# Waiting for the preceding coefficient operation in the relational layers

## The edit

Every coefficient operation but the first now waits until the semaphore that these operations count up themselves stands at the number of those before it, which means that the preceding one has completed. The operations, their order and their buffers are the same.

```diff
                         n = l * ET + i
                         if n >= CSL:
                             v.wait_ge(e_used, n - CSL + 1)
+                        if n >= 1:
+                            v.wait_ge(e_coef, n)
                         v.scalar_tensor_tensor(
                             coefs[:, n % CSL, :, :], iota_n[:, 0:WL].unsqueeze(1).broadcast_to([P, B, WL]),
                             rel_l[:, i:i + 1], coef_l[l][:, i, :].unsqueeze(2).broadcast_to([P, B, WL]),
```

## What the kernel has to compute

```python
def _rgcn_layer(x, edge_index, edge_type, edge_attr, basis, att, root, bias):
    weight = jnp.einsum('rb,bio->rio', att, basis)        # 16 types from 8 bases
    H = jnp.einsum('ni,rio->nro', x, weight)
    src = jnp.concatenate([edge_index[0], loop])
    dst = jnp.concatenate([edge_index[1], loop])
    ...
    msg = H[src, et] * ea[:, None]
    summ = jax.ops.segment_sum(msg, dst, num_segments=n)
    cnt = jax.ops.segment_sum(jnp.ones_like(ea), dst, num_segments=n)
    agg = summ / cnt[:, None]
    return agg + x @ root + bias
...
h = relu(_layer_norm(h + _rgcn_layer(h, ...), g, b))      # twice
```

## Where the time went without the edit

| | before |
|---|---|
| time, median of 3 | 2427.0 us |
| profiled execution, its own time | 2427.46 us |
| its span in the profile | 2425.6 us |
| PE busy | 1835.2 us (76%) |
| DVE busy | 1084.8 us (45%) |
| POOL busy | 1288.5 us (53%) |
| first and last coefficient operation start at | 1140.5 us, 2191.0 us |

### Profiler output for the unedited kernel

One profiled execution on the slowest core, in us unless ns is written; L12 is line 12 of the kernel. 1 busy time (PEld: TensorE's weight loads), 2 busy tenths in 40 slices (PEclk: granted clock), 3 DMA queues, 4 the chain that ended last, 5 costly groups with the idle time before them and its releaser, 6 DMA issues.

```text
span 2425.6 us, 33455 instructions
## 1 busy us (share of the span) xinstructions
PE 1835.2 (76%) x9451; PEld 1450.5 (60%) x9451; DVE 1084.8 (45%) x3822; ACT 693.3 (29%) x1628; POOL 1288.5 (53%) x1329
## 2 busy tenths in 40 slices
PE   3146665555599999996988999996899998997272
PEld 3034443333376776774877787784778887885151
DVE  4456776666323333323243433433254545545243
ACT  2133333333233333332222222221332323322020
POOL 0367777777050000002777777772777777772424
PEclk9566675655699999998999899897999999998596
DMA  3762222222500000001444444443344444443455
GB/s 104 235 203 64 63 62 66 63 65 64 184 17 22 1 22 11 1 12 51 119 127 132 133 127 140 130 129 115 115 126 123 137 123 125 127 129 94 165 160 163
DMA packets 164673, 245.56 MB, mean 101 GB/s; under 512 B 32870, under 2 KB 130924, under 8 KB 164124
## 3 DMA queue, kind: packets, MB, share of 16 engines
q0 software_dynamic: 52544, 137.02, 20.9%
q1 hardware_dynamic: 111964, 106.44, 13.7%
HBM read 188.49 MB, written 54.85 MB: 100 GB/s over the span
## 4 chain that ended last, share of the span: by engine, by line
PE 47%; DMA 19%; POOL 13%; DVE 7%; issue 7%; ACT 3%; SPq 2%; DVEq 0%; POOLq 0%; ACTq 0%
PE bank L1198 16%; PE bank L1258 9%; DMA region_m<-h_table,src_idx 7%; POOL region_r L649 6%; POOL region_m L649 6%; DMA region_r<-gat_table,src_idx 5%; PE bank L1097 5%; PE bank L1128 5%; PE bank L1109 4%; SPq L451 2%; DMA region_b<-sorted_x 2%; PE bank L1244 1%; DMA aggr<-region_o 1%; DVE region_b L1497 1%; POOL sorted_x L707 1%
## 5 line engine op out<-in xcount | busy, mean ns | idle before, releaser
L649 POOL DMA_INDIRECT region_m<-h_table,src_idx x782 | 793.3, 1014 | 245.5 <-issue 175.2
L649 POOL DMA_INDIRECT region_r<-gat_table,src_idx x391 | 381.4, 975 | 224.1 <-issue 93.3
L1258 PE MATMUL bank<-region_b,region_m 128*128 128x96 f32 x3128 | 425.2, 289 | 85.2 <-DMA region_m<-h_table,src_idx 78.7
L1258 PEld LDWEIGHTS bank<-region_b,region_m 128*128 128x128 f32 x3128 | 393.9, 201 | 123.5 <-issue 121.9
L1198 PE MATMUL bank<-region_m 128*128 128x256 f32 x1856 | 456.0, 408 | 4.6 <-ACT region_m L887 4.6
L1198 PEld LDWEIGHTS bank<-region_m 128*128 128x128 f32 x1856 | 381.5, 209 | 63.1 <-issue 5.4
L1743 DVE TENSOR_TENSOR region_m<-region_m 128x256 f32<-128x256 f32 x50 | 21.5, 431 | 485.7 <-DMA region_m<-aggr 485.7
L772 ACT ACTIVATE region_b<-region_r,region_b 128x69 f32<-128x69 f32 x391 | 137.1, 353 | 332.5 <-DMA region_r<-gat_table,src_idx 332.2
L1058 PE MATMUL bank<-region_a,region_m 128*65 128x128 f32 x836 | 197.4, 391 | 38.6 <-DVE region_a L1571 31.5
L1777 DVE SCALAR_TENSOR_TENSOR region_b<-iota_n,rel_l,region_a 128x96 f32<-128x96 f32 x782 | 192.5, 312 | 75.6 <-PE bank L1258 61.0
L688 POOL COPY idx<-src_idx 128x1 int32 x2 | 1.1, 560 | 421.7 <-issue 421.7
(11 more groups left out here) (290 smaller groups left out, 2111.0 us busy)
## 6 DMA issues: line engine op xcount, KB each, us to landing
aggr<-region_o SPq DMA_DIRECT2D x4, 3328.0 KB, 28.6
region_m<-aggr SPq DMA_DIRECT2D x100, 128.0 KB
region_m<-h_table,src_idx POOLq DMA_INDIRECT x782, 2.8
sorted_x<-region_o SPq DMA_DIRECT2D x1, 7168.0 KB, 22.9
aggr<-region_m SPq DMA_DIRECT2D x112, 64.0 KB
region_b<-sorted_x SPq DMA_DIRECT2D x56, 128.0 KB, 2.3
sorted_o<-region_a SPq DMA_DIRECT2D x56, 128.0 KB, 1.9
region_m<-h_table SPq DMA_DIRECT2D x50, 128.0 KB, 3.4
```

The source lines that it names most:

```text
L649: pool.indirect_dma_start(out=out, out_offset=None, in_=table, in_offset=bass.IndirectOffsetOnAxis(ap=at, axis=0)).then_inc(done, 16)
L1258: last = pe.matmul(sums[:, :, bass.ds(first, WL)], ring[:, n % RING, k * P:(k + 1) * P], coefs[:, n % CSL, :, :], start=False, stop=False, ...
```

## Forecast, written ahead of the run

GpSimd's gathers were taken to set the pace in the relational layers, 1028 us on one queue. VectorE's added 90 us counted zero and gathers gave back about 3 us, for 2424 us, between 2406 and 2438.

## Timing with the edit

New time over old: 0.9858, so faster.

The kernel with the waits takes 2389.25 us (median of 4 runs, 2384.57 to 2391.28) against 2424.36 us of the kernel before in the same comparison (4 runs): 0.9858 of the time, 95% interval 0.9836 to 0.9880, or 35.1 us less. The forecast was 2424 us, between 2406 and 2438.

A forecast was written before the change was run, and what follows sets the result against it.

The forecast's parts named there:

- VectorE's added time is off the path, so its cost on the end is zero: Relational layers: waits add 1.6 us per 14 coefficient operations, 90 us over all 782, hidden by VectorE's 9.94 us idle; zero.
- What can move the time is GpSimd, held up by unbroken runs of VectorE: Relational layers' gathers: if unbroken coefficient runs delay them, gaps may return some time; one gather took 1.99 us, median 946 ns.
- Of 53 us of excess over the median gather, about 3 us come back: The 782 gathers: 68 ns each over the median, 53 us; half would be 26 us (2401 us), about 3 us counted on.
- TensorE, busy most of the time, lets only part of the gain through: End of the kernel: only part of GpSimd's gain arrives, since TensorE is busy mostly too; about 3 us counted on.
- The strongest way to slower, the same contention for longer: Gathers beside longer coefficient groups: 0.25 us more for each of 56 groups, ending at 2441 us; slower given 0.18.

## Review

### Why the prediction missed: it left VectorE's time off the path, rightly, and put GpSimd's gain at under a tenth

**The cause.** The gain comes from GpSimd's gathers. While VectorE made coefficients back to back, a gather that met such a run at the wrong moment stood still until 0.82 us after the run's end. The wait for the preceding operation drains VectorE between two of them, that is, lets one complete before the next starts, and the gather gets through. The 782 gathers went from 793.3 to 751.6 us of busy time, 41.7 us, and the kernel from 2424.36 to 2389.25 us, 35.1 us.

Three runs hold this up. With the number row of the operation read from PSUM in the first layer and no wait added, the operations still overlapped, but the long stalls of that layer went and those of the second stayed; the kernel took 2406.83 us. With 758 added waits that were always met, the stalls stayed and the time was that of before, 1.0011 of it. With the drain and few wait instructions of their own (109, where the changed kernel has 758), the stalls were gone and the time was 2394.71 us. Over all kernels the time follows the mean gather: 1014 and 1016 ns at 2424 to 2428 us, 983 ns at 2407 and 2410 us, 974 ns at 2401 us, 971 ns at 2398 us, 964 ns at 2395 us, 961 ns at 2389 us.

The Trainium skill, page "SBUF — State Buffer", section "Who interferes with whom", says that a VectorE instruction with two SBUF inputs contends with a GpSimd instruction that reads SBUF, and one with at most one SBUF input outside the two-port modes does not. The run with the operand in PSUM agrees: longest gather of that layer 1.64 us, ahead of the first coefficient, against 4.74 us before. The same section calls the port pair that the two engines share "an exclusive lock". The trace does not show it held through a run: a gather that starts 0.88 us into a run of 3.29 us takes the usual 0.95 us, and only some of the later ones stall.

**Step by step:**

- *VectorE's added time is off the path, so its cost on the end is zero.* Right. The added time was larger than the 90 us that were worked out. The prediction divided 3.29 us by 14 for a pitch of 235 ns, where it is 229 ns from start to start, and it expected 350 ns with the wait, where it was 421 ns: 782 x (421 - 229) ns is about 150 us. Most of the missing part is the second wait of each operation, some 63 ns; with a single wait the pitch was 358 ns. TensorE still waited for a coefficient once, for 1.7 us, and VectorE's idle time before the node tiles, waiting for the sums, gave up 119.5 us, from 485.7 to 366.2 us.
- *What can move the time is GpSimd, held up by unbroken runs of VectorE.* Right for this change, and the prediction had the row for it, a gather of 1.99 us across the end of a run. But an unbroken run is not enough: with one large operand in PSUM, and with a wait for the operation before the preceding one as an instruction of its own, the operations overlapped as before (229 ns apart), and the stalls went all the same, but for one of 3.60 us with that wait. Gaps are one remedy, not the condition.
- *Of 53 us of excess over the median gather, about 3 us come back.* This is the step that failed, a term mis-sized: 35.1 us came back. Two halves went wrong. The excess was taken as one sum, of which half might be VectorE's, 26 us; sorted by what VectorE did beside each gather, about 45 of the 53 us lay under runs of coefficients, and of that about 2 us is left. And the gain was cut down from 26 to 3 us on the way to the end, as TensorE was busy too; but 35.1 of 41.7 us arrived.
- *TensorE, busy most of the time, lets only part of the gain through.* This was the reason for that cut, and it was wrong, as TensorE's busy time is not fixed. From its first product of edges in each layer, the two layers became 41.0 us shorter; in them TensorE's waiting fell by 13.4 us and its busy time by 27.6 us at nearly the same count of products. The mean granted clock rose from 0.90 to 0.93 in the first layer and from 0.94 to 0.96 in the second (1.0 is 2.4 GHz, 0.5 is 1.2 GHz, and the mean says how the stretch divides between them). The rise goes with the stalls: where one operand in PSUM freed the first layer alone, its clock went from 0.90 to 0.94 and TensorE's busy time from 492.0 to 474.7 us, while the second layer kept 0.94 and 461.9 us.
- *The strongest way to slower, the same contention for longer.* It did not happen: a run of 14 takes 5.79 us in place of 3.29, and gathers inside it take 0.95 us. With the drain the gathers no longer paid for the length of a run.

**What stays open.** The overlap is not the whole of it. Waiting for the operation before the preceding one left the operations 229 ns apart, and yet took the time to 2401 us where that wait stood in the queue as an instruction of its own, and to 2410 us where the operation carried it. The same number of waits for the operation 14 places back brought nothing (2428 us). So it matters how far ahead operations are let go; why those two differ, no run here tells. Nor does one tell why the stalls sit where they do: in the kernel before, 17 of the 18 gathers that began 2.1 to 2.2 us into a run stalled, of the 79 in the first 1.4 us none, and of the 30 later than 2.2 us one.

### What to carry to other kernels

Look at the tail of GpSimd's gathers, not at their median, and put each long one beside what VectorE ran: a constant distance between the end of a VectorE run and the end of the long gathers (0.82 us here) points at the blocker. Where VectorE has slack and gathers set the pace, a drain between its operations with two large operands in SBUF buys gather time with VectorE time; a wait at every seventh operation already bought about 29 us, of the 35 us with a wait at each. One operand in PSUM freed the gathers without VectorE time (307 against 310 ns for an operation). A term that the trace can sort (excess under runs against excess elsewhere) should be sorted before it is given a token value. And that another engine is busy is no reason to cut a gain: TensorE was busy for 27.6 us less in the two layers once the gathers came without stalls.

### What the runs showed of the hardware

- A gather of 0.946 us at the median stood still for up to 3.8 us beside VectorE operations of 0.31 us each, when those were issued back to back with two large operands in SBUF. With one of the two in PSUM an operation took as long (307 against 310 ns), and no gather beside such operations was over the median by more than 0.4 us.
- The wait for the preceding operation costs VectorE about 130 ns an operation (229 to 358 ns), and a second wait beside it about 63 ns more (421 ns); a second wait that is always met costs nothing that shows (14 operations in 3.29 us with and without).
- TensorE's mean granted clock in the first layer was 0.90 with the stalls of the gathers and 0.94 without them, where nothing but the place of one VectorE operand was changed in that layer; TensorE's busy time there went from 492.0 to 474.7 us at nearly the same count of products.
